# A transformer layer with its 128x128 transposes moved from TensorE to transposing transfers

**Profile.** One profiled execution on the slowest core, in us unless ns is written; L12 is line 12 of the kernel. 1 busy time (PEld: TensorE's weight loads), 2 busy tenths in 40 slices (PEclk: granted clock), 3 DMA queues, 4 the chain that ended last, 5 costly groups with the idle time before them and its releaser, 6 DMA issues.

```text
span 1648.4 us, 23010 instructions; the slowest of 8 cores (1645.1 to 1648.4 us)
## 1 busy us (share of the span) xinstructions
PE 1497.0 (91%) x7328; PEld 642.2 (39%) x7328; DVE 814.3 (49%) x1522; ACT 683.5 (41%) x1145; POOL 128.2 (8%) x131
## 2 busy tenths in 40 slices
PE   2566789999999988899999999999999999999998
PEld 0222234444443433344444434434444444444443
DVE  2566666656665655565666656531023333333333
ACT  1344556666666644566666666663400000000000
POOL 2011101101011100101011010010000000000000
PEclk8678889999999999999999999999999999999999
DMA  9952112314434342221213212154055345534521
GB/s 182 169 112 77 39 52 78 103 64 100 118 103 128 90 111 82 93 87 65 78 64 103 77 65 78 52 180 165 1 204 179 106 150 179 179 103 150 178 74 45
DMA packets 35492, 175.67 MB, mean 107 GB/s; under 512 B 3968, under 2 KB 3984, under 8 KB 32048
## 3 DMA queue, kind: packets, MB, share of 16 engines
q1 hardware_dynamic: 31248, 113.78, 19.6%
q0 software_dynamic: 4128, 60.41, 15.2%
HBM read 133.81 MB, written 71.30 MB: 124 GB/s over the span
## 4 chain that ended last, share of the span: by engine, by line
PE 83%; ACT 5%; DVE 4%; issue 3%; ACTq 2%; DMA 2%; DVEq 1%; POOL 1%; POOLq 0%
PE FB L458 24%; PE SS L518 13%; PE YS L518 13%; PE DQ L377 7%; PE YS L421 5%; PE DK L367 4%; PE DK L435 4%; PE SS L400 4%; PE DQ L435 3%; PE DQ L458 3%; ACT sb_hst L571 3%; DMA sb_wq<-wq 2%; ACT sb_E L553 2%; ACTq L528 1%; PE FB L444 1%
## 5 line engine op out<-in xcount | busy, mean ns | idle before, releaser
L458 PE MATMUL FB<-sb_ln3T,sb_w 128*128 128x512 bf16 x1856 | 439.5, 380 | 13.2 <-ACT sb_hst L571 10.6
L553 ACT ACTIVATE sb_E<-SS 128x1024 bf16<-128x1024 f32 x280 | 286.2, 1022 | 112.0 <-PE SS L400 102.0
L458 PEld LDWEIGHTS FB<-sb_ln3T,sb_w 128*128 128x128 bf16 x1856 | 175.5, 98 | 229.5 <-issue 30.6
L571 ACT ACTIVATE sb_hst<-FB,sb_b1f 128x512 bf16<-128x512 f32 x216 | 148.4, 687 | 230.9 <-PE FB L458 230.8
L527 ACT ACTIVATE sb_st<-sb_st,sb_epsc 128x1 f32<-128x1 f32 x128 | 37.0, 289 | 445.9 <-DVE sb_st L797 426.7
L421 PE MATMUL YS<-sb_E,sb_VR 128*128 128x512 bf16 x560 | 159.2, 385 | 5.3 <-DVE sb_yT L702 5.1
L377 PE MATMUL DQ<-sb_wq,sb_lnT 128*128 128x512 bf16 x512 | 125.1, 389 | 8.6 <-DMA sb_wq<-wq 8.6
L400 PE MATMUL SS<-sb_qT,sb_KT 64*128 64x512 bf16 x560 | 112.7, 398 | 19.0 <-ACT sb_E L553 19.0
L792 DVE TENSOR_TENSOR sb_w<-SS,sb_w 128x512 f32<-128x512 f32 x32 | 22.1, 692 | 187.1 <-PE SS L518 187.1
L650 DVE TENSOR_REDUCE sb_st<-sb_sq 128x8 f32<-128x512 bf16 (+1 forms) x96 | 57.0, 593 | 114.6 <-ACT sb_sq L540 114.6
L518 PE MATMUL SS<-sb_w,sb_hb 128*128 128x512 bf16 x512 | 111.8, 379 | 0.9 <-ACT sb_hb L571 0.9
(11 more groups left out here) (80 smaller groups left out, 1474.2 us busy)
## 6 DMA issues: line engine op xcount, KB each, us to landing
hs<-sb_hst SPq DMA_DIRECT2D x56, 512.0 KB, 3.0
sb_xa<-x SPq DMA_DIRECT2D x32, 512.0 KB, 4.7
sb_xr<-x SPq DMA_DIRECT2D x32, 512.0 KB, 5.4
x1s<-sb_xr SPq DMA_DIRECT2D x32, 512.0 KB, 3.7
sb_w<-x1s SPq DMA_DIRECT2D x32, 512.0 KB, 4.2
sb_w<-hs POOLq DMA_DIRECT2D x4, 4096.0 KB, 17.6
y<-sb_w SPq DMA_DIRECT2D x32, 512.0 KB, 2.9
sb_hb<-hs POOLq DMA_DIRECT2D x3, 4096.0 KB, 17.2
```

The lines of the kernel that those rows point to most:

```text
L458: ins = e.matmul(f_bank(f)[:, :], w1[:, off:off + 128], ln3T[sup % 2][:, c * 512:(c + 1) * 512], start=(c == 0), stop=(c == 7))
L553: e.activation(E[n % 4][:, :], SS[:, :], AF.Exp, scale=0.125).then_inc(S["a_exp"], 1)
L571: e.activation(dst, f_bank(f)[:, :], AF.Relu, bias=b1f[:, m:m + 1]).then_inc(S["a_f"], 1)
```

**Old kernel.**

| stretch of the span (us) | length | PE busy | DVE busy | ACT busy | granted clock | DMA share |
|---|---|---|---|---|---|---|
| 0 to 60 | 60 | 21.89 | 21.15 | 10.45 | 0.80 | 0.98 |
| 60 to 110 | 50 | 31.21 | 29.93 | 16.94 | 0.70 | 0.91 |
| 110 to 400 | 290 | 251.87 | 182.07 | 171.89 | 0.93 | 0.22 |
| 400 to 700 | 300 | 275.09 | 176.67 | 173.35 | 0.99 | 0.36 |
| 700 to 1000 | 300 | 287.83 | 182.35 | 192.66 | 1.00 | 0.22 |
| 1120 to 1648 | 528 | 517.32 | 164.49 | 45.15 | 0.99 | 0.38 |

**Task.**

```
x = x + layernorm(attn(layernorm(x)))          # x: 16 x 2048 x 1024
x = x + layernorm(ffn(layernorm(x)))
attn: q = x @ Wq.T (16 heads of 64), k, v = x @ Wkv.T (4 heads of 64)
      q, k divided by their norms, then rotated (RoPE)
      mask = (cols <= rows) & (cols > rows - 512)
      y = softmax(where(mask, q k^T / 8, -inf)) v;   y @ Wproj.T
ffn:  relu(x @ w1 + b1) @ w2 + b2              # 1024 -> 4096 -> 1024
```

**Modification.** TensorE's transposes, their PSUM views and VectorE's copies out of PSUM go. SyncE issues transposing transfers from SBUF to SBUF instead: one for a tile's first LayerNorm, one for its third, and two for its queries and keys. Its queue is put in a new order. The transposed first LayerNorm gets a second buffer. FFN groups move to other positions and use two banks, FB and DQ1, in the whole stage; in VectorE's program a value step's division now stands before the position's piece. GpSimd issues the four loads of w1 one a tile and not at once.

```diff
@@ -35,7 +35,7 @@
 
 
 POSITIONS = 10
-F_POS = (1, 2, 3, 4, 5, 6, 8, 9)
+F_POS = (0, 1, 2, 4, 6, 7, 8, 9)
 F_LAG = 6
 W2_SLOT = 10
 NF = NTILES * 8
...
-        lnT = sb("lnT", [128, D], BF16, first)
+        lnT = [sb(f"lnT{p}", [128, D], BF16, first) for p in range(2)]
...
@@ -178,8 +179,6 @@
         DQ0 = ps("DQ0", [128, 512])
         DQ1 = ps("DQ1", [128, 512])
         FB = ps("FB", [128, 512])
-        t12 = DQ1[:, :].bitcast(BF16)
-        t3 = FB[:, :].bitcast(BF16)
 
         S = {s: ctx.enter_context(nc.semaphore(s)) for s in SEMS}
 
@@ -199,15 +198,18 @@
                 return None
             return 8 * (i - F_LAG) + F_POS.index(p)
 
-        def groups_until(i, p):
-
-            return 8 * (i - F_LAG) + sum(q < p for q in F_POS) if i >= F_LAG else 0
 
 
         F_TWO = 8 * (NTILES - F_LAG)
 
         def f_bank(f):
-            return DQ1 if f >= F_TWO and f % 2 == 1 else FB
+            if f < F_TWO:
+                return DQ1 if F_POS[f % 8] in (0, 6, 8) else FB
+            return DQ1 if f % 2 == 0 else FB
+
+        def f_before(f):
+
+            return next((g for g in range(f - 1, max(f - 5, -1), -1) if f_bank(g) is f_bank(f)), None)
 
 
         def sync_program(e):
@@ -232,19 +234,55 @@
                 e.dma_start(out=h_d[sup, :, part * 2048:(part + 1) * 2048],
                             in_=hst[b % 2][:]).then_inc(S[f"d_h{b % 2}"], 16)
 
+
+            def turn_ln1(j):
+                e.wait_ge(S["g_ln1"], j + 1)
+                if j >= 2:
+                    e.wait_ge(S["p_q"], 2 * (j - 1))
+                e.dma_start_transpose(out=heads(lnT[j % 2][:, :], 8), in_=ln1[:]).then_inc(S[f"d_l{j % 2}"], 16)
+
+            def turn_ln3(j):
+                e.wait_ge(S["g_ln3"], j + 1)
+                if j >= 2:
+                    e.wait_ge(S[f"d_t{j % 2}"], 16 * (j // 2))
+
+                if j >= 8:
+                    e.wait_ge(S["p_f"], 32 * (j // 4 - 1))
+                dst = heads(ln3T[(j // 4) % 2][:], 8)[:, :, (j % 4) * 128:(j % 4) * 128 + 128]
+                e.dma_start_transpose(out=dst, in_=ln3[:]).then_inc(S[f"d_t{j % 2}"], 16)
+
+            def turn_qk(j):
+                e.wait_ge(S["v_rope"], j + 1)
+
+                if j >= 2:
+                    e.wait_ge(S["p_s"], STEP0[j - 1])
+                e.dma_start_transpose(out=heads(qT[j % 2][:], 8), in_=qr[:, 0:D]).then_inc(S[f"d_q{j % 2}"], 16)
+                o = (j % 6) * 256
+                e.dma_start_transpose(out=heads(KT[:, o:o + 256], 2), in_=qr[:, D:QK]).then_inc(S[f"d_q{j % 2}"], 16)
+
             load_xa(0)
             load_xa(1)
+            turn_ln1(0)
+            turn_ln1(1)
+            turn_qk(0)
             for i in range(NTILES + F_LAG):
+
+                if F_LAG < i <= F_LAG + NTILES - 4:
+                    spill_h(2 * (i - 1 - F_LAG) + 1)
+                if 2 <= i <= NTILES + 1:
+                    turn_ln3(i - 2)
                 if i + 2 < NTILES:
                     load_xa(i + 2)
                 if i < NTILES:
                     load_xr(i)
+                if i + 2 < NTILES:
+                    turn_ln1(i + 2)
                 if F_LAG <= i < F_LAG + NTILES - 4:
                     spill_h(2 * (i - F_LAG))
+                if i + 1 < NTILES:
+                    turn_qk(i + 1)
                 if 1 <= i <= NTILES:
                     store_x1(i - 1)
-                if F_LAG <= i < F_LAG + NTILES - 4:
-                    spill_h(2 * (i - F_LAG) + 1)
 
 
             def load_x1(j):
@@ -285,7 +323,7 @@
                 e.wait_ge(S["a_ln1"], j + 1)
 
                 if j >= 1:
-                    e.wait_ge(S["p_t1"], j)
+                    e.wait_ge(S[f"d_l{(j - 1) % 2}"], 16 * ((j - 1) // 2 + 1))
                 e.tensor_scalar(ln1[:], xa[j % 2][:], nm, rstd, OP.add, OP.mult).then_inc(S["g_ln1"], 1)
 
             def x1_add(j):
@@ -297,7 +335,7 @@
                 _, _, _, _, rstd, nm = stats(3, j)
                 e.wait_ge(S["a_ln3"], j + 1)
                 if j >= 1:
-                    e.wait_ge(S["p_t3"], j)
+                    e.wait_ge(S[f"d_t{(j - 1) % 2}"], 16 * ((j - 1) // 2 + 1))
                 e.tensor_scalar(ln3[:], xr[j % 3][:], nm, rstd, OP.add, OP.mult).then_inc(S["g_ln3"], 1)
 
             e.dma_start(out=ident[:], in_=ident_d).then_inc(S["d_c"], 16)
@@ -310,9 +348,9 @@
             ln1_out(0)
             e.dma_start(out=wp[:], in_=wp_d).then_inc(S["d_wp"], 16)
             ln1_out(1)
-            for i in range(4):
-                w1_part(i)
             for i in range(NTILES + 1):
+                if i < 4:
+                    w1_part(i)
                 if i + 2 < NTILES:
                     ln1_out(i + 2)
 
@@ -321,7 +359,8 @@
                 if i == NTILES - 1:
 
                     e.wait_ge(S["p_q"], 2 * NTILES)
-                    e.wait_ge(S["p_t2"], 2 * NTILES)
+                    for p in range(2):
+                        e.wait_ge(S[f"d_q{p}"], 16 * NTILES)
                     e.wait_ge(S["d_w2b"], 128)
                     w2_part(0)
                     w2_part(1)
@@ -351,49 +390,33 @@
 
 
         def pe_program(e):
-            def t1(j):
-                e.wait_ge(S["g_ln1"], j + 1)
-                if j >= 1:
-                    e.wait_ge(S["v_t2"], 2 * j)
-                for c in range(8):
-                    ins = e.transpose(t12[:, c * 128:(c + 1) * 128], ln1[:, c * 128:(c + 1) * 128], ident[:])
-                ins.then_inc(S["p_t1"], 1)
-
             def kv(j):
-                e.wait_ge(S["v_t1"], j + 1)
+                e.wait_ge(S[f"d_l{j % 2}"], 16 * (j // 2 + 1))
                 if j >= 3:
                     e.wait_ge(S["v_pj"], 2 * (j - 2) - 1)
                 for c in range(8):
-                    ins = e.matmul(DK[:, :], lnT[:, c * 128:(c + 1) * 128], wkv[:, c * 512:(c + 1) * 512],
+                    ins = e.matmul(DK[:, :], lnT[j % 2][:, c * 128:(c + 1) * 128], wkv[:, c * 512:(c + 1) * 512],
                                    start=(c == 0), stop=(c == 7))
                 ins.then_inc(S["p_kv"], 1)
 
             def q(j, half):
                 if half == 0 and j >= 3:
                     e.wait_ge(S["v_pj"], 2 * (j - 2))
+
+                if half == 1 and j > F_LAG:
+                    e.wait_ge(S["a_f"], 8 * (j - 1 - F_LAG) + 1)
                 bank = (DQ0, DQ1)[half]
                 for c in range(8):
                     off = c * 1024 + half * 512
-                    ins = e.matmul(bank[:, :], lnT[:, c * 128:(c + 1) * 128], wq[:, off:off + 512],
+                    ins = e.matmul(bank[:, :], lnT[j % 2][:, c * 128:(c + 1) * 128], wq[:, off:off + 512],
                                    start=(c == 0), stop=(c == 7))
                 ins.then_inc(S["p_q"], 1)
-
-            def t2(j, part):
-                if part == 0:
-                    e.wait_ge(S["v_rope"], j + 1)
-                    cols = (0, 1, 2, 3, 8, 9)
-                else:
-                    e.wait_ge(S["v_t2"], 2 * j + 1)
-                    cols = (4, 5, 6, 7)
-                for n, c in enumerate(cols):
-                    ins = e.transpose(t12[:, n * 128:(n + 1) * 128], qr[:, c * 128:(c + 1) * 128], ident[:])
-                ins.then_inc(S["p_t2"], 1)
 
             def scores(i, s):
                 ch = chunks_of(i)
                 half, j = s // len(ch), ch[s % len(ch)]
                 n = STEP0[i] + s
-                e.wait_ge(S["v_t2"], 2 * i + 1 + half)
+                e.wait_ge(S[f"d_q{i % 2}"], 32 * (i // 2 + 1))
                 if n > 0:
                     e.wait_ge(S["a_exp"], n)
                 for h in range(2):
@@ -436,23 +459,17 @@
                                    start=(c == 0), stop=(c == 7))
                 ins.then_inc(S["p_pj"], 1)
 
-            def t3_out(j, groups):
-                e.wait_ge(S["g_ln3"], j + 1)
-                if groups > 0:
-                    e.wait_ge(S["a_f"], groups)
-                for c in range(8):
-                    ins = e.transpose(t3[:, c * 128:(c + 1) * 128], ln3[:, c * 128:(c + 1) * 128], ident[:])
-                ins.then_inc(S["p_t3"], 1)
-
-            def ffn1(f, turned):
+            def ffn1(f):
                 sup, m = f // 32, f % 32
                 if f == 0:
                     e.wait_ge(S["d_w1"], 64)
-                e.wait_ge(S["v_t3"], turned)
-                if f == F_TWO + 1:
-                    e.wait_ge(S["v_t2"], 2 * NTILES)
-                if f > 0:
-                    e.wait_ge(S["a_f"], f if f <= F_TWO else f - 1)
+                for p in range(2):
+                    e.wait_ge(S[f"d_t{p}"], 32 * (sup + 1))
+
+                if f_bank(f) is DQ1 and f < F_TWO:
+                    e.wait_ge(S["v_qkn"], 3 * min(f // 8 + F_LAG + (f % 8 > 0) + 1, NTILES))
+                if f_before(f) is not None:
+                    e.wait_ge(S["a_f"], f_before(f) + 1)
                 for c in range(8):
                     off = (c * 8 + m // 4) * 512 + (m % 4) * 128
```

(46 more changed lines are left out.)

**Predicted.** TensorE was taken to set the attention stage's pace, busy 287.8 of 300 us. Transposes and waits removed, 62.9 us in 17.5 tiles, gave 115 us over 32; about 60%, 70 us, was counted: 1,580 us, between 1,535 and 1,700.

**After the run.** Run time went down by 1.1%.

The changed kernel takes 1631.2 us where the kernel before takes 1649.65: ratio 0.9885, 95% interval [0.9871, 0.9899], 18.5 us less. The ratios leave out the executions in which one die was disturbed (without them the two medians are 1630.41 and 1649.31 us), and where a time is given with "about", it is the ratio times the 1650 us of the kernel before.

What follows compares the result with a forecast made beforehand.

Steps and rivals of the forecast that it cites:

- the right side: Whole kernel: the change makes it faster, chance 0.67, against 0.04 for the same and 0.29 for slower.
- 60% of 115 us: Over 32 tiles: 3.6 us a tile saved on TensorE, 115 us, counted at about 60%, 70 us.
- The price of a transposing transfer: SyncE's queue: no row shows it; 3 to 5 us assumed, as plain 512 KB transfers land in 3.0 to 5.4.
- some 7 us of room for the queries: Between rotated queries and next tile's first scores: about 9.7 us, some 7 with shorter tiles; two transfers fit.
- The path to the other side: Queries' transposing pair needs about 13 us; each tile's scores wait some 6 us, ending near 1,720 us; slower 0.29.
- 2.1 us a tile of transposes on TensorE: Attention stage: 26 transposes a tile leave TensorE, in three groups busy 37.2 us in 600 us.
- 1.5 of waits around them: TensorE waits that go, in 600 us: 11.6 and 4.5 before transposes, 1.8 before key/value product, 7.8 before FFN groups.
- the step foreseen, waits that come back: Attention stage: removed TensorE waits partly return as waits for ScalarE's exponentials, one reason to count only about 60%.

**Why the prediction was wrong.**

I expected 1,580 us, 70 us less; the kernel took 1631.2, 18.5 less. It lay in the range of 1,535 to 1,700 and on the right side, but well short of the gain.

- **Main cause.** The outcome is the difference of two large effects: the steady tiles, from the first scores of tile 6 (with which the FFN groups begin) to the second FFN product, take 66.9 us less (982.2 to 915.3), and the start up to tile 6 takes 47.4 us more (216.2 to 263.6). The step of the prediction that failed is the one that gave the start no loss: it counted 60% of 115 us, in part "since the first tiles are bound by loads", as if a stage bound by loads could only fail to gain. In truth the change put transfers that tiles 0 to 5 wait for beside and behind the loads of weights in the DMA engines. How many us later than in the kernel before a tile's key and value product starts shows where the time went:

| kernel | tile 1 | tile 3 | tile 5 | tile 7 |
|---|---|---|---|---|
| changed | 17.9 | 26.4 | 49.2 | 47.3 |
| with fifteen sixteenths of w1 not loaded | 15.3 | 12.8 | 15.5 | 14.7 |
| with the x loads ahead of the third LayerNorm's transpose, and so ahead of w1 | 18.2 | 26.3 | 27.4 | 24.8 |

The parts below are read from this table.

- Some 15 to 18 us come from the first transposes, which run beside wkv, wq and wp: the first, issued at 11.17 us, landed at 45.1. That w1 plays little part in it is shown (15.3 of the 17.9 stay without most of it); that these three loads make all of it is not. With wp alone loaded later the first transpose landed 12.6 us sooner and the next one was held up by as much: about 1,631 us.
- Some 9 us come from the queries of tile 1, whose transpose took 9.41 us to issue behind a quarter of w1 and 1.23 without most of w1.
- Some 23 us come from the loads of x for tiles 4 and 5, which took 17 us each, and that is no matter of how fast a transpose is: the change put these loads behind the third LayerNorm's transpose in SyncE's queue and spread the loads of w1, one quarter a tile, so that each of the two came to stand 1.5 us behind a quarter. With the x loads issued ahead of w1 the kernel took 1611.14 us, with most of w1 not loaded about 1,602. The prediction priced neither the spread loads nor the new order of the queue. The transposes with w1 loaded at once, as before, were not tried.
- **The shared engines were there to be read.** The DMA share of the kernel before was 0.98 in the first 60 us and 0.91 in the next 50. The Trainium skill, page "DMA: Bandwidth & Descriptors", section "Issuing engines are not separate DMA queues", says that transfers of all issuing engines run on the same 16 DMA engines and interleave. The runs agree: with most of GpSimd's w1 loads gone, SyncE's transpose of tile 1's queries took 1.23 us to issue and not 9.41, and its x loads of tiles 4 and 5 about 7 us and not 17.
- **The price of a transposing transfer** in the steady stage was judged right. It was assumed to land like a plain one in 3 to 5 us, with some 7 us of room for the queries; it lands in 3.2 us, the keys' in 2.4, and from 400 to 1000 us no wait of TensorE in the changed kernel ends with one. The Trainium skill, page "Advanced Engine Details and Errata", section "X-Bar Transpose (TRN2)", calls them as fast as regular transfers. By time to landing that comes near (plain ones of 512 KB take 2.9 to 4.9 us, the transposing ones 3.2 us for half the bytes); by the DMA engines' time the measurement differs, an estimated 181 against 352 GB/s (worked out below).
- **The path to the other side** was a queries' pair that takes 13 us in every tile. It came true at tile 1 alone (9.41 us to issue, then 3.58), while weights moved.
- **The size of the steady gain was right by luck, its reason mostly wrong.** The prediction added 2.1 us a tile of transposes on TensorE and 1.5 of waits around them, and counted 60%, some 2.2 us a tile, since waits for ScalarE's exponentials would come back. A tile gained 2.6 us (34.17 to 31.55). But with the transposes on SyncE's queue and the FFN groups back at their old positions and bank, it gained 0.5 (33.70), and the kernel, whose start is as late, took 1689.28 us, slower than before. TensorE's busy time fell by some 1.5 us a tile, not 2.1, and its idle time rose by 1.1: the transposes had filled time in which the scores wait for ScalarE's exponential, which in ScalarE's order stands behind the chain of the projection and the third LayerNorm. So the step foreseen, waits that come back, took most of the gain and not 40%. What the prediction named nowhere are the new positions of the FFN groups. With the transposes gone they give, in one bank, a tile of 32.21 us and 1646.65 us; the second bank then takes it to 31.55 and 1631.2; the second bank without the positions gives 33.54 and about 1,685. The groups moved into the freed time are thus most of the gain. New positions with the transposes left on TensorE were not tried, so what the positions would give by themselves is open.

**What to carry to other kernels.**

Work taken off the busiest engine is gained only where something else can stand in its place: look which chain of other engines ran beneath it, and move independent work there in the same change. Work given to the DMA engines is priced in the stage where they are fullest, not by its median, and what the first tiles wait for is issued ahead of bulk loads. An x load issued 1.5 us behind a bulk load took 17 us to land; issued 3.4 to 3.8 us ahead of it, it stood on no chain of waits any more.

**What the runs showed of the hardware.**

- The transposing transfers' packets are small, and by an estimate they cost about twice the engine time a byte. The hardware queue by the page of the changed kernel (packets, MB, share of 16 engines):

```profile
q1 hardware_dynamic: 141840, 141.06, 29.1%
```

  The kernel before has 31,248 packets, 113.78 MB and 19.6% there. The 128 transposing transfers thus add 110,592 packets of some 250 bytes (27.28 MB), where the plain ones average 3.6 KB. If the plain ones took what they took before (19.6% of 1648.4, 323 us, 352 GB/s), the transposing ones took 151 us (29.1% of 1628.9, less 323), 181 GB/s while they moved. This is an estimate: the two kinds were not timed apart.

- A transposing transfer holds SyncE's queue 1.2 us at issue when the engines are free (plain ones 0.3 to 0.5 us), and as long as 9.41 us (changed kernel) and 14.73 us (wp loaded later) when they are loading weights; everything behind it in the queue waits too. Plain loads were held as well: one of x, issued behind a quarter of w1, held the queue 10.11 us.
- With the old positions and two banks, 4.62 and 4.19 us in which TensorE waited were each followed by a granted clock of 0.50, the lower level, over the next 4.0 us; over three tiles of the same run with waits of 1.9 us and less it stayed at 1.00. In the changed kernel waits of 2.78 and 3.35 us were followed by a clock of 0.55 over some 3 us.
